# Attention written out as sixteen steps, a free-running ring of PSUM banks, and the maximum's terms on POOL

## The chip, the core and the metric

One core of a Trainium2 chip runs the whole kernel as one program. The metric is the time of one execution in device microseconds (us). TensorE is called PE here, VectorE DVE, ScalarE ACT, GpSimd POOL and SyncE SP; SP issues the DMAs of the attention.

## The reference, cut to what is computed

A macaron block on x of 4 x 1024 tokens with 128 features: half a routed feed-forward layer, causal attention with 16 heads of 8 features, half the same feed-forward layer again, each on a layer norm of x.

```python
    x = x + 0.5 * _L0_ffn_ref(_layernorm(x, axis=-1), ...)
    x = x + _L0_attn_ref(_layernorm(x, axis=-1), ...)
    x = x + 0.5 * _L0_ffn_ref(_layernorm(x, axis=-1), ...)
...
        scores = jnp.einsum('bhqd,bhkd->bhqk', q, k) * Hd ** (-0.5)
        scores = jnp.where(causal[None, None], scores, -jnp.inf)
        probs = jax.nn.softmax(scores, axis=-1)
        out = jnp.einsum('bhqk,bhkd->bhqd', probs, v)
        return out @ Wo + bo
```

The feed-forward layer sends each token to one of 8 experts (128 to 512 to 128 features), after a norm with the expert's own gain and shift.

## The kernel before

The program is a row of phases, each a block of five instruction streams (one for each engine) that ends with all engines meeting: setup, route, expert, qkv, attention, route, expert, last. The change touches the attention, and one line of the second route phase that reads its result.

The attention works through 16 groups, four for each of 4 batch rows; a group is four heads. It is a pipeline of steps. In step n the engines make the probabilities and the products of group n, and beside that the row maxima that group n + 1 will need. Ahead of step 0 stands a prologue that makes the maxima of group 0.

The row maxima need scores of their own. `fill` (kind "S") has PE compute a 128 x 512 block of scores into one of three PSUM banks, and `empty` has DVE reduce it to 4 maxima for each row. There are 36 such blocks in a group: 10 for the lower half of the queries (`low`) and 26 for the upper (`high`). Blocks on the diagonal get a mask added by one more matmul. When a half is done, DVE reduces the block maxima to the negated row maximum (`neg_max`), which is then split into three bfloat16 terms by four small operations (cast, subtract, cast, subtract; `split_max`). PE transposes the terms into a bank (kind "M", one for each half), DVE copies them out, and SP stores them to DRAM and loads them back as three more rows of the group's query operand (`move_max`). With these rows the scores of the main part come out of PE with the maximum already taken off.

The main part of a step has ten units `u`. In each, PE makes two pairs of scores (`score_pair`, two heads in a pair), ACT takes their exponentials (L1039), POOL zeroes what lies above the diagonal where the unit has such a block (units 0, 1, 2, 7, 8, 9; L1018), and PE multiplies the probabilities by the values (`products`, float32, L1202), one unit behind the scores. Units 0 to 2 are the lower half of the queries. ACT copies the finished halves out (L1044, L1046), and in the next step PE transposes them into ring banks (kind "E") and DVE divides by the row sums.

The ring's entries of a step are 36 S, 2 M and 2 E, 40 in all, dealt out four to a unit. Their order is `step_ring`: the M of the own group's upper half stands at place 5, the two E of the step before at 7 and 9. PE issues the first entry of a unit between its two score pairs, the second behind them, then the products of the unit before, then the rest. PE may fill a bank when DVE has emptied what was in it. The banks repeat with every step, so the last entry of a step takes bank 1, which is the bank of the entry two before it.

DVE does the four operations of a split one by one, each behind one ring entry. The split for the upper half of the own group begins with the step; that for the lower half of the next group begins when its 10 S entries are empty.

Each of the five engines runs the steps in a hardware loop `Fori(0, B)` with four steps in its body, so the loop is gone through four times and jumps back three times. Counts to wait for are worked out in registers from the loop's index. Since the loop has no special last step, step 15 also makes maxima for a 17th group, from operands loaded again from batch row 0, and step 0 has two E entries whose result goes to a spare place of `att`.

Of the kernel before, what the change touches and what calls it, by code (L numbers as in the profile page):

```python
# [6 lines left out]
F32 = mybir.dt.float32  # L7
# [6 lines left out]
B, T, D = 4, 1024, 128  # L14
# [195 lines left out]
def route_phase(nc, sh, f, a):  # L210
# [5 lines left out]
    with ExitStack() as ctx:  # L216
# [206 lines left out]
        def _(pe):  # L423

            def att_transposes(g):
                if g >= 2:
                    pe.wait_ge(attT_ready, g - 1)
                for j in range(4):
                    ins = nc.tensor.transpose(ps_att[g % 2][:, j * P:(j + 1) * P], sh.att[:, TB + 4 * g + j, :],
                                              sh.ident[:])  # L430
# [469 lines left out]
def attention_phase(nc, sh):  # L900

    low, high = maximum_units(0), maximum_units(1)  # L910
    prologue_ring = [("S", u) for u in low + high]
    prologue_ring.insert(len(low) + 8, ("M", 0))
    step_ring = list(prologue_ring)
    step_ring.insert(5, ("M", 1))
    step_ring.insert(7, ("E", 0))
    step_ring.insert(9, ("E", 1))
    NPRO, NRING = len(prologue_ring), len(step_ring)

    prologue_banks = [i % 3 for i in range(NPRO - 1)] + [1]
    step_banks = [i % 3 for i in range(NRING - 1)] + [1]  # L920
    assert prologue_banks[-4:] == step_banks[-4:] == [0, 1, 2, 1]

    def since(banks, i, before):

        line = before + banks[:i]
        return line[::-1].index(banks[i]) + 1 if banks[i] in line else None
# [11 lines left out]
    share = [(NRING * u // NU, NRING * (u + 1) // NU) for u in range(NU)]  # L938

    with ExitStack() as ctx:  # L940
# [5 lines left out]
        split_step, split_ready, neg_maxT_ready, rden_ready = sem("split_step"), sem("split_ready"), sem("neg_maxT_ready"), sem("rden_ready")  # L946
# [14 lines left out]
        ring_bank, o_bank, scores = sh.bank[0:3], sh.bank[3], sh.two_banks[2:4]  # L961
# [4 lines left out]
        def _(sp):  # L966
            def move_max(group, g, half):

                sp.wait_ge(neg_maxT_ready, group * 2 + half + 1)
# [9 lines left out]
            move_max(0, 0, 0)  # L979
            with sp.Fori(0, B) as b:  # L980
                for g in range(NG):
                    n = b * NG + g
                    move_max(n, g, 1)


                    if g < NG - 2:
                        load_ops(sp, sh, b, g + 2)
                    else:
                        load_ops(sp, sh, (b + 1) % B, g - (NG - 2))
                    move_max(n + 1, (g + 1) % NG, 0)  # L990
            for g in range(NG):
                sp.wait_ge(op_loaded[g], 16 * OP_LOADS * (B + (g < 2)))
# [320 lines left out]
```

## Time and profile before

| | |
|---|---|
| times of 3 runs | 949.95, 949.8, 945.92 us; median 949.8 us |
| the profiled execution, given as its span | 951.7 us |
| busy share of the span | PE 80%, DVE 68%, ACT 52%, POOL 34% |
| mean granted clock of PE | 0.882 |
| attention's prologue, from its first matmul to the first exponential | 232.7 to 259.4 us |
| steps 0 to 15, to the copy of the last half output | 259.4 to 767.3 us |

The profile is of one execution. A step is counted here from one start of ACT's copy L1046 to the next, which is the last ACT instruction of a step. A granted clock of 1.00 is 2.4 GHz, 0.50 is 1.2 GHz.

### The profile page before, as it was taken

Reading aid. Unit: us, or ns where it says so; the run is one execution under the profiler, and the core shown is the slowest. Engines: PE = TensorE matmul, PEld = TensorE weight load, DVE = VectorE, ACT = ScalarE, POOL = GpSimd, SP = SyncE. Lnnn points to the kernel's source line nnn. Section 1 sums busy time; section 2 is a strip of 40 time slices with the busy share of each in tenths; the row PEclk is TensorE's granted clock in tenths of the full one; section 3 lists DMA queues with packets and bytes.
Section 4 is the critical chain, followed back from the end, with each engine's and each line's share of the span. In section 5 each row is a group of like instructions: output and inputs, shape, how many; then the busy total and the mean of one; then the engine's idle time right before and its main releaser. Section 6 shows DMA issues by size and latency. Waiting matters only on the chain. (4 is left out here: it accounts for less than half of the span.)

```text
span 951.7 us, 20513 instructions
## 1 busy us (share of the span) xinstructions
PE 763.0 (80%) x5640; PEld 373.7 (39%) x5641; DVE 646.2 (68%) x1614; ACT 494.1 (52%) x747; POOL 325.5 (34%) x392
## 2 busy tenths in 40 slices
PE   2469996383999999799997999988999974499980
PEld 1247774251233323233332333333333352277760
DVE  7744343683977887588876887886888879643433
ACT  7744442481065565456754665565656648244430
POOL 6347774564111211121121112211221124477760
PEclk9769999596598998789988999998999997599995
DMA  9511111345011001101110111011001101211116
GB/s 286 174 50 51 51 51 37 89 137 178 21 38 37 17 25 36 28 19 32 38 37 5 37 38 27 18 33 38 22 21 34 38 2 45 64 51 51 52 42 179
DMA packets 52512, 53.02 MB, mean 56 GB/s; under 512 B 8685, under 2 KB 40593, under 8 KB 52288
## 3 DMA queue, kind: packets, MB, share of 16 engines
q1 hardware_dynamic: 47424, 41.54, 15.1%
q0 software_dynamic: 4992, 10.23, 4.0%
q8 instruction: 57, 0.93, 0.4%
q14 instruction: 39, 0.32, 0.1%
HBM read 33.63 MB, written 18.11 MB: 54 GB/s over the span
## 5 line engine op out<-in xcount | busy, mean ns | idle before, releaser
L1090 DVE TENSOR_REDUCE block_max<-psum 128x4 f32<-128x512 f32 x612 | 396.3, 686 | 92.5 <-PE psum L1158 61.3
L1039 ACT ACTIVATE a_probs<-psum 128x1024 f32<-128x1024 f32 (+1 forms) x320 | 287.4, 940 | 215.4 <-PE psum L1178 214.5
L1152 PE MATMUL psum<-k_op,q_op 64*128 64x128 bf16 (+2 forms) x1360 | 214.0, 277 | 43.7 <-PEq L705 16.2
L1018 POOL TENSOR_SCALAR_AFFINE_SELECT a_probs<-a_probs 128x512 f32<-128x512 f32 x128 | 80.1, 636 | 419.3 <-ACT a_probs L1039 419.3
L1152 PEld LDWEIGHTS psum<-k_op,q_op 64*128 64x128 bf16 x1360 | 86.2, 98 | 247.2 <-DVE block_max L1090 181.5
L1202 PE MATMUL psum<-a_probs,v_aug 128*32 128x512 f32 (+3 forms) x1536 | 166.7, 522 | 0.8
L1178 PE MATMUL psum<-q_op,k_op 64*128 64x512 bf16 (+3 forms) x768 | 139.3, 339 | 8.8 <-issue 8.8
L580 DVE TENSOR_TENSOR e_hid<-psum,b_bc 128x512 f32<-128x512 f32 x78 | 54.0, 692 | 89.3 <-PE psum L618 89.3
L544 POOL DMA_INDIRECT ys_dram<-e_yo,scatter_row x78 | 77.3, 991 | 36.5 <-issue 18.3
L535 POOL DMA_INDIRECT e_xg<-xn_dram,gather_row x78 | 76.5, 981 | 38.4 <-issue 18.3
L648 PE MATMUL psum<-w_sb,e_hT 128*128 x624 | 86.2, 281 | 3.0 <-ACT e_hT L565 3.0
L618 PE MATMUL psum<-w_sb,e_xT 128*128 x156 | 84.6, 625 | 1.6 <-issue 1.5
L648 PEld LDWEIGHTS psum<-w_sb,e_hT 128*128 128x128 f32 x624 | 75.6, 191 | 23.9 <-issue 22.8
L565 ACT ACTIVATE e_hT<-psum 128x512 f32<-128x512 f32 x78 | 46.6, 597 | 70.0 <-PE psum L628 70.0
L555 ACT ACTIVATE e_xT<-psum,cgbT 128x128 f32<-128x128 f32 x78 | 35.7, 458 | 62.2 <-PE psum L614 62.2
L1178 PEld LDWEIGHTS psum<-q_op,k_op 64*128 64x128 bf16 x768 | 44.6, 95 | 37.3 <-issue 33.3
L1158 PE MATMUL psum<-mask_qk,identb 128*128 128x512 bf16 x136 | 58.5, 430 | 0.0
L1202 PEld LDWEIGHTS psum<-a_probs,v_aug 128*32 128x32 f32 x1536 | 34.4, 110 | 42.5 <-issue 39.7
L594 DVE TENSOR_TENSOR e_yo<-psum,b_bc 128x128 f32<-128x128 f32 x78 | 22.8, 292 | 40.9 <-PE psum L648 40.9
L628 PE MATMUL psum<-ident,e_hid 128*128 128x128 f32 x312 | 48.3, 278 | 0.5
L87 POOL TENSOR_TENSOR norm_rstd<-norm_var_eps,neg_half 128x8 f32<-128x8 f32 (+1 forms) x24 | 34.8, 1452 | 37.7 <-DVE norm_var_eps L81 37.4
L95 ACT ACTIVATE y_sb<-x_sb,norm_shift,norm_rstd 128x128 f32<-128x128 f32 x80 | 32.1, 484 | 24.8 <-POOL norm_shift L88 23.1
(142 smaller groups left out, 675.4 us busy)
## 6 DMA issues: line engine op xcount, KB each, us to landing
xn_dram<-att_sb SPq DMA_DIRECT2D x8, 512.0 KB, 3.2
att_sb<-ys_dram SPq DMA_DIRECT2D x8, 512.0 KB, 6.2
q_op<-q_dram SPq DMA_DIRECT2D x36, 96.0 KB
k_op<-k_dram SPq DMA_DIRECT2D x36, 96.0 KB
q_op<-q_dram SPq DMA_DIRECT2D x108, 32.0 KB
k_op<-k_dram SPq DMA_DIRECT2D x108, 32.0 KB
q_dram<-q_parts SPq DMA_DIRECT2D x8, 384.0 KB, 2.9
k_dram<-q_parts SPq DMA_DIRECT2D x8, 384.0 KB, 3.5
```

The costliest lines, as they stand in the source:

```text
L535: nc.gpsimd.indirect_dma_start(xg[i % NX][:], None, sh.xn_dram, bass.IndirectOffsetOnAxis(ap=sh.gather_row[:, i:i + 1], axis=0)) \
L544: nc.gpsimd.indirect_dma_start(sh.ys_dram, bass.IndirectOffsetOnAxis(ap=sh.scatter_row[:, i:i + 1], axis=0), yo[i % NX][:], None).then_inc ...
L580: nc.vector.tensor_tensor(hid[k % 2][:], ps_h[k % 2][:], sh.b1bc[:, bass.ds(e * F, F)], ALU.add).then_inc(h_ready, 1)
L618: nc.tensor.matmul(ps_h[k % 2][:], xT[k % 2][:], sh.w1[:, bass.ds(e, 1), :].rearrange("p o f -> p (o f)"), start=True, stop=True).then_inc ...
L648: ins = nc.tensor.matmul(ps_o[k % 2][:, 0:D], hT[k % 2][:, c * P:(c + 1) * P], sh.w2[:, bass.ds(e[k], 1), c, :].rearrange("p o d -> p (o d)"),
L1018: nc.gpsimd.affine_select(out=block, in_=block, compare_op=ALU.is_ge, fill=0.0, base=0, pattern=[[0, 2], [0, 2], [1, P]], channel_multipli ...
L1039: nc.scalar.activation(probs[u % 2][:, pair, :, cols], scores[pair].rearrange("p (h q) -> p h q", q=QW)[:, :, cols], ACT.Exp, scale=SCALE) ...
L1090: nc.vector.tensor_reduce(places(what), bank.rearrange("p (a q) -> p a q", q=P), axis=AX.X, op=ALU.max).then_inc(ring_empty, 1)
L1152: ins = nc.tensor.matmul(bank[:, col:col + width * P], q_op[g][rows, h // 2, t * P:(t + 1) * P], k_op[g][rows, h // 2, j * P:(j + width) * ...
L1158: ins = nc.tensor.matmul(bank, sh.identb[:], sh.mask_qk[:].rearrange("p a q -> p (a q)"), start=False, stop=True)
L1178: ins = nc.tensor.matmul(scores[pair][:, col:col + width], k_op[g][rows, pair, kt * P:(kt + 1) * P], q_op[g][rows, pair, q0:q0 + width], s ...
L1202: ins = nc.tensor.matmul(o_bank[ADDED * h:ADDED * (h + 1), at:at + width], v_aug[g % 2][:, kt, h, :], probs[u % 2][:, h // 2, h % 2, col:c ...
```

## The change

Every engine's loop is written out: `for n in range(STEPS)` instead of the hardware loop, so all counts to wait for, and all addresses, are constants. The ring runs on freely: entry number `at`, counted from the beginning, takes bank `at % 3`, and may be filled when entry `at - 3` is empty. Step 15 has only three entries (M of the own upper half, and the two E), one beside each of its units 0, 1 and 2; step 0 has no E. Loads of operands stop with the last group that needs them. DVE keeps the reduce that makes the negated row maximum (`row_max`); the four operations of the split are done by POOL (`split_max`), each waiting for the one before, ahead of the masks of unit 0 (upper half, own group) and between the masks of units 2 and 7 (lower half, next group). The array `att` loses its spare place.

```diff
+    def step_entries(n):
+        if n == STEPS - 1:
+            return [("M", 1), ("E", 0), ("E", 1)]
+        return full_ring if n else [e for e in full_ring if e[0] != "E"]
...
         def _(pool):
...
+            def split_max(group, half):
...
+                def stepped(ins):
+                    split_steps[0] += 1
+                    ins.then_inc(split_step, 1)
+                    pool.wait_ge(split_step, split_steps[0])
+                pool.wait_ge(neg_max_ready, group * 2 + half + 1)
+                stepped(nc.gpsimd.tensor_copy(part(0), nm))
+                stepped(nc.gpsimd.tensor_tensor(rm, nm, part(0), ALU.subtract))
+                stepped(nc.gpsimd.tensor_copy(part(1), rm))
+                nc.gpsimd.tensor_tensor(part(2), rm, part(1), ALU.subtract).then_inc(split_ready, 1)
...
+            for n in range(STEPS):
+                split_max(n, 1)
+                for u in range(FIRST_HIGH):
+                    mask_unit(n, u)
+                if n + 1 < STEPS:
+                    split_max(n + 1, 0)
+                for u in range(FIRST_HIGH, NU):
+                    mask_unit(n, u)
...
+            def bank_for(at):
+
+                if at >= RING:
+                    pe.wait_ge(ring_empty, at - RING + 1)
+                return ring_bank[at % RING]
...
-            with pe.Fori(0, B) as b:
-                for g in range(NG):
-                    n = b * NG + g
...
+            for n in range(STEPS):
+                for u in range(NU):
+                    if u == 0:
+                        pe.wait_ge(neg_max_loaded[0], n * 32 + 32)
+                    if u == FIRST_HIGH:
+                        pe.wait_ge(neg_max_loaded[1], n * 32 + 32)
+                    beside = beside_unit(n, u)
+                    score_pair(n, u, 0)
+                    for i, entry in beside[0:1]:
+                        fill(entry, starts[n] + i, n + 1)
+                    score_pair(n, u, 1)
```

The first place is the start of a step on DVE. Before, each split operation stands behind one reduce of a ring entry (names: `a_neg_max` the row maximum, `a_split` the terms; an ISA or REGISTER_ALU row makes a count to wait for):

```order
L1073 TENSOR_REDUCE a_neg_max<-block_max 128x16
L1088 REGISTER_ALU
L1090 TENSOR_REDUCE block_max<-psum 128x2x2
L1076 ISA
L1078 CAST a_split<-a_neg_max 128x4x4
L1088 REGISTER_ALU
L1090 TENSOR_REDUCE block_max<-psum 128x2x2
L1076 REGISTER_ALU
L1080 TENSOR_TENSOR a_remain<-a_neg_max,a_split 128x16
```

With the change DVE has the same reduces with nothing between them, up to the copy of the transposed terms (L1096, before L1093):

```order
L1085 TENSOR_REDUCE a_neg_max<-block_max 128x16
L1091 TENSOR_REDUCE block_max<-psum 128x2x2 x4
L1091 TENSOR_REDUCE block_max<-psum 128x4
L1096 COPY a_neg_maxT<-psum 48x128
L1091 TENSOR_REDUCE block_max<-psum 128x4
```

What moved is the four operations of the split (two shown before), with the register work between them gone.

The second place is POOL in a step. Before, it has the masks of the probabilities and, at the step's end, the copy of the values for the step after the next:

```order
L1018 AFFINE_SELECT a_probs<-a_probs 128x4x128
L1014 ISA
L1018 AFFINE_SELECT a_probs<-a_probs 128x4x128 x2
L1014 ISA
L1018 AFFINE_SELECT a_probs<-a_probs 128x4x128
L1014 ISA
```

With the change, step 0 reads so on POOL:

```order
L1013 CAST a_split<-a_neg_max 128x4x4
L1014 TENSOR_TENSOR a_remain<-a_neg_max,a_split 128x16
L1015 CAST a_split<-a_remain 128x4x4
L1016 TENSOR_TENSOR a_split<-a_remain,a_split 128x4x4
L1025 AFFINE_SELECT a_probs<-a_probs 128x4x128 x4
L1013 CAST a_split<-a_neg_max 128x4x4
```

The split now stands in one queue with the masks, ahead of those of units 0 to 2.

The third place is PE at the end of the loop's body and in the last step. Before, the last products of a loop body are followed by the jump back:

```order
L1202 MATMUL psum<-a_probs,v_aug 32x256 [waits a_masked]
L1202 MATMUL psum<-a_probs,v_aug 32x256 x3
L1214 REGISTER_ALU
L1214 COMPARE_AND_BRANCH
L1166 MATMUL psum<-ident,o_sb 128x128 [waits a_o_low_read,a_ring_empty]
```

With the change, step 15 follows on step 14 without a jump, and begins so (L1195 the score pairs, L1167 the transpose of the split terms, L1173 an E entry):

```order
L1220 MATMUL psum<-a_probs,v_aug 32x256 [waits a_masked,a_probs_ready]
L1220 MATMUL psum<-a_probs,v_aug 32x256 x3
L1195 MATMUL psum<-q_op,k_op 128x512 [waits a_neg_max_loaded0]
L1195 MATMUL psum<-q_op,k_op 128x512
L1167 MATMUL psum<-identb,a_split 128x128 [waits a_split_ready,a_ring_empty]
L1195 MATMUL psum<-q_op,k_op 128x512 x2
L1195 MATMUL psum<-q_op,k_op 128x384 [waits a_probs_ready]
L1195 MATMUL psum<-q_op,k_op 128x128
L1195 MATMUL psum<-q_op,k_op 128x384
L1195 MATMUL psum<-q_op,k_op 128x128
L1173 MATMUL psum<-ident,o_sb 128x128 [waits a_o_low_read,a_ring_empty]
```

In step 15 the transpose of the terms has moved up from place 5 to behind the first score pair, and no S entry stands between the score pairs.

## Rows read from the trace of the kernel before

**Rows 1.** Windows, the prologue and step 0; PEclk is PE's granted clock

```profile
232.70:259.38 26.68, 24.40 (x95) 7.92 (x95) 23.41 (x43) 0.00 (x1) 9.52 (x3) 0.50 0.12 32
259.38:289.61 30.23, 29.37 (x241) 10.67 (x240) 24.57 (x53) 18.39 (x22) 5.01 (x8) 0.89 0.12 31
```

**Rows 2.** Windows, one for each of steps 1 to 15 (five of them)

```profile
core 0: us, PE busy (x) PEld busy (x) DVE busy (x) ACT busy (x) POOL busy (x), PEclk, DMA share, GB/s
289.61:321.77 32.16, 30.22 (x244) 11.28 (x242) 25.24 (x54) 18.77 (x23) 5.40 (x9) 0.89 0.10 29
321.77:351.11 29.34, 27.40 (x244) 10.27 (x242) 25.05 (x53) 18.77 (x22) 5.40 (x9) 1.00 0.11 30
...
383.21:419.42 36.21, 30.02 (x244) 11.07 (x246) 25.09 (x54) 19.10 (x23) 5.40 (x9) 0.86 0.10 27
...
512.93:549.54 36.61, 29.73 (x244) 10.91 (x246) 25.08 (x54) 19.10 (x22) 5.40 (x9) 0.86 0.10 26
...
640.68:676.23 35.55, 29.20 (x244) 10.91 (x246) 25.09 (x53) 19.10 (x22) 5.40 (x9) 0.90 0.11 27
...
736.47:767.27 30.80, 28.88 (x243) 10.72 (x240) 25.15 (x54) 18.77 (x22) 5.40 (x9) 0.94 0.11 30
sum 477.66, PE 435.01 PEld 161.81 DVE 377.30 ACT 282.55 POOL 81.02; mean PE 29.00 PEld 10.79 DVE 25.15 ACT 18.84 POOL 5.40
```

**Rows 3.** Timeline of PE at the first jump back

```profile
386.00 0.61 PE L1178 MATMUL psum<-q_op,k_op 64*128 64x512 bf16 x2 [2.86 <-issue]
389.15 0.39 PE L1152 MATMUL psum<-k_op,q_op 64*128 64x256 bf16 x1 [2.54 <-issue]
```

**Rows 4.** Timeline, start of the step at 321.77: DVE, POOL, PE

```profile
322.48 0.29 DVE L1073 TENSOR_REDUCE a_neg_max<-block_max 128x16 f32<-128x128 f32 x1
...
325.54 0.16 DVE L1084 TENSOR_TENSOR a_split<-a_remain,a_split 128x16 bf16<-128x16 f32 x1
...
324.36 0.64 POOL L1018 TENSOR_SCALAR_AFFINE_SELECT a_probs<-a_probs 128x512 f32<-128x512 f32 x1 [2.06 <-ACT a_probs L1039]
...
325.75 0.23 PE L1162 MATMUL psum<-identb,a_split 128*128 128x128 bf16 x1 [0.61 <-DVE a_split L1084]
326.04 1.06 PE L1202 MATMUL psum<-a_probs,v_aug 128*32 128x512 f32 x8
```

**Rows 5.** Waits: total us, times, longest us

```profile
PE psum L1162 <- DVE a_split L1084: 7.4, 12, 0.6
```

**Rows 6.** Timeline of DVE in the middle of that step

```profile
334.17 0.69 DVE L1090 TENSOR_REDUCE block_max<-psum 128x4 f32<-128x512 f32 x1
...
334.86 0.69 DVE L1090 TENSOR_REDUCE block_max<-psum 128x4 f32<-128x512 f32 x1
...
339.21 7.46 DVE L1090 TENSOR_REDUCE block_max<-psum 128x4 f32<-128x512 f32 x12 [0.40 <-PE psum L1152]
```

**Rows 7.** POOL's small operations: lines (busy us, mean ns), then timeline in the qkv phase

```profile
L88 POOL TENSOR_TENSOR norm_shift<-norm_neg_mean,norm_rstd 128x8 f32<-128x8 f32 (+1 forms) x24 | 5.0, 210 | 1.9
L126 POOL CAST identb<-ident 128x128 bf16<-128x128 f32 x1 | 0.3, 289 | 0.1
...
191.99 1.01 POOL L87 TENSOR_TENSOR norm_rstd<-norm_var_eps,neg_half 128x4 f32<-128x4 f32 x1 [3.27 <-DVE norm_var_eps L81]
193.08 0.20 POOL L88 TENSOR_TENSOR norm_shift<-norm_neg_mean,norm_rstd 128x4 f32<-128x4 f32 x1
```

**Rows 8.** Timeline of ACT in step 15

```profile
744.61 0.60 ACT L1039 ACTIVATE a_probs<-psum 128x512 f32<-128x512 f32 x1 [3.70 <-PE psum L1178]
...
758.08 1.94 ACT L1039 ACTIVATE a_probs<-psum 128x1024 f32<-128x1024 f32 x2 [0.55 <-PE psum L1178]
...
767.27 0.60 ACT L1046 ACTIVATE o_sb<-psum 128x512 f32<-128x512 f32 x1 [1.88 <-PE psum L1202]
```

**Rows 9.** Timeline of PE: first products of the step at 351.11

```profile
355.39 1.93 PE L1202 MATMUL psum<-a_probs,v_aug 128*32 128x512 f32 x8
```

**Rows 10.** Timeline of PE: an E entry in the step at 321.77

```profile
327.59 0.60 PE L1166 MATMUL psum<-ident,o_sb 128*128 128x128 f32 x4
```

**Rows 11.** The page's part 3: instruction fetches by DMA (packets, MB, share)

```profile
q8 instruction: 57, 0.93, 0.4%
```

More of the change, by code:

```diff
@@ new lines, in empty_all @@
+            def empty_all(entries, first, group):
+                seen = 0
+                for i, (kind, what) in enumerate(entries):
+                    if kind == "S":
+                        empty_scores(first + i, what)
+                        seen += 1
+                        if seen == len(low):
+                            dve.wait_ge(ring_empty, first + i + 1)
+                            row_max(0)
+                    elif kind == "M":
+                        empty_split(first + i, group - what, what)
+                    else:
+                        empty_out(first + i, group - 2, what)
@@ new lines, in fill_split, with fill_out @@
+            def fill_split(at, group, half):
+                bank = bank_for(at)
+                pe.wait_ge(split_ready, group * 2 + half + 1)
+                nc.tensor.transpose(bank.bitcast(BF16)[:, 0:P], split[:, half, :], sh.identb[:]).then_inc(ring_full, 1)
+            def fill_out(at, n, half):
+                bank = bank_for(at)
+                pe.wait_ge((o_low_read, o_high_read)[half], n + 2)
+                for j in range(HT):
+                    ins = nc.tensor.transpose(bank[:, j * P:(j + 1) * P],
+                                              sh.o_sb[:, half * QW + j * P:half * QW + (j + 1) * P], sh.ident[:])
+                ins.then_inc(ring_full, 1)
@@ L1160, in fill @@
+            def fill(entry, at, group):
+                kind, what = entry
+                if kind == "S":
+                    fill_scores(at, what, group)
                 elif kind == "M":
-                    pe.wait_ge(split_ready, group * 2 + what + 1)
-                    ins = nc.tensor.transpose(bank.bitcast(BF16)[:, 0:P], split[:, what, :], sh.identb[:])
-                else:
-                    pe.wait_ge((o_low_read, o_high_read)[what], n + 1)
-                    for j in range(HT):
-                        ins = nc.tensor.transpose(bank[:, j * P:(j + 1) * P],
-                                                  sh.o_sb[:, what * QW + j * P:what * QW + (j + 1) * P], sh.ident[:])
@@ L1244, in build @@
+            for half in range(2):
+                fill_out(starts[STEPS] + half, STEPS - 1, half)
 def build(nc, a, out):
```

307 lines of the change are left out of this document (132 added, 175 removed).

## Prediction

> **What bounds the kernel now.** I read the page first, for the share of each phase: the attention takes 535 of 951.7 us, and the rest of the program keeps its instructions. Windows over its parts come next: the prologue runs at a granted clock of 0.50 throughout, and step 0 at 0.89 [rows 1].
>
> Windows cut at ACT's last copy of each further step give 15 periods that sum to 477.66 us [rows 2]. They come in two kinds. Three are 36.21, 36.61 and 35.55 us: those that contain the loop's jump back. The other 12 share 477.66 - 108.37 = 369.29 us, 30.77 each. Within these 12, four have a granted clock of 1.00 and take 29.34 or 29.35 us; four take some 32.1 us at 0.89, four some 30.9 us at 0.94. So a step has a floor of 29.34 us as it is now written, a loss to the clock of 30.77 - 29.34 = 1.43 us on average, and at three places a loss to the loop.
>
> No engine is busy all of 29.34 us by more than a modelled matmul row can tell: PE shows 27.4, DVE 25.05, ACT 18.77 [rows 2]. The timeline of that step tells which one sets the pace where. In the middle DVE reduces 12 banks back to back, 7.46 / 12 = 0.62 us each [rows 6], and PE waits for banks. At the start it is the chain of PE: DVE makes the row maximum at 322.48, the last split operation comes at 325.54, PE waits 0.61 us for it before it can transpose the terms, and the products of unit 0, which stand behind that transpose, begin at 326.04 [rows 4]. From there PE is busy without a gap until the middle. What is late there is late for the step.
>
> **The change part by part.**
>
> *The loop.* At a jump back PE sits twice with no wait shown, 2.86 and then 2.54 us [rows 3], 5.4 us in all. The three periods exceed 30.77 by 108.37 - 92.31 = 16.1 us, 5.4 each: the same number from other rows. Written out there is no jump: **-16.1 us**. The price is code to fetch; it comes under the rivals. The register work between waits I cost at nothing, above and below: with it DVE still spaces its reduces by 0.62 us, so it is hidden behind the reduce before it.
>
> *The split's first half-step, start of a step.* PE's wait for the split is 7.4 us in 12 steps, 0.62 each [rows 5]; in the steps behind a jump it does not appear. With the change POOL can start when the row maximum ends, 322.48 + 0.29 = 322.77, say 322.85. Four operations on 128 x 16 have no row on POOL; the nearest are a two-input one on 128 x 8 at 0.21 us and a cast of 128 x 128 at 0.29, and a dependent pair has a gap of 193.08 - 193.00 = 0.08 [rows 7]. So the chain takes 4 x 0.21 + 3 x 0.08 = 1.1 us, with 0.29 instead 1.4, and ends at 323.9 to 324.3. POOL's mask of unit 0 stands behind it in the queue, and the products behind the mask. The mask begins at 324.36, when ACT releases it, and ends at 325.00 [rows 4], so it is not delayed. PE was ready for the transpose at 325.75 - 0.61 = 325.14 and no longer waits; the products may follow at once. Both ends of the price leave time to spare, so I take the whole **-7.4 us**. The bounds are 0, if the chain is slower than its rows (a rival below), and no more than this, since what PE did before 325.14 stays in its order.
>
> *The split's other half, in the middle.* There DVE sets the pace, and with a split operation behind it a reduce takes 334.86 - 334.17 = 0.69 instead of 0.62 us. Four of these in 15 steps: 0.27 x 15 = **-4.0 us**, and 0.3 in the prologue. POOL's four operations there stand ahead of no mask before unit 7's, and cost nothing.
>
> *The 17th group.* Step 15 took 30.80 us. Without its 36 S entries ACT is the engine with most to do: 18.77 us [rows 2], and the 1.88 us between the last exponential and the copy [rows 8]. Of ACT's other waits (3.70 at unit 2, some 0.55 in each middle unit [rows 8]) the middle ones are DVE's pace and go; some 2 us at units 2 and 3, from masks and products in PE's order, I let stay. The transpose of the terms now stands behind the first score pair: PE holds the second pair until DVE's row maximum and POOL's chain are done, at 323.9 or 2.2 us into a step, so ACT's second exponential starts some 2.9 us into the step instead of 1.5, and 1.4 us are lost. That makes 24.1 us at the upper clock. The step starts with little for PE to do, so I add 1.7 us for a low clock, and take 25.8, **-5.0 us**. Ends: 0 if PE stays at the lower clock, where two score pairs of 0.61 us [rows 3] and products of 1.93 [rows 9] outlast ACT's 1.94 in a unit; -8 if neither loss comes.
>
> *Step 0's two E entries* go: 0.60 us of PE each, in the stretch where PE sets the pace [rows 10]: **-1.2 us**.
>
> *The ring.* The old order gave the last entry a bank two entries old. PE's wait for it lies behind a score pair and shows no gap, so I cost it at 0. The loads that go were on SP's queue, where nothing waited for them: 0.
>
> *The clock.* In 8 of the 12 undisturbed steps the granted clock is below 1.00, for 1.5 or 2.8 us of lost time [rows 2]. The matmuls show where: the first products of the step at 351.11 take 1.93 us [rows 9] for 1.06 in the step at 1.00 [rows 4]. Up to there PE has had scores alone since the step began, 326.04 - 321.77 = 4.3 us, broken by waits. The change makes this thin stretch shorter by 0.6 us, and the steps' length changes, so falls should get fewer. By how much no row shows: between none fewer (0) and all gone (1.43 x 14 = 20 us). I take half, **-10 us**. The Trainium skill speaks against that: its page "TensorE: Matmul & The Clock Gate", section "A second HAM failure mode: psum-queue depth-cycling", says that short idle times of PE between groups of matmuls that cycle through PSUM banks are enough to make its clock swing between the two levels. The new ring still cycles through three banks and PE's fills still wait for DVE to empty them, so by the page all falls would remain and the sum below would be 34 us. The trace agrees half: four steps with the same ring ran at 1.00 throughout.
>
> The sum: 16.1 + 7.4 + 4.0 + 0.3 + 5.0 + 1.2 + 10 = 44 us, so 951.7 becomes 907.7 us for a profiled execution. The runs' median is 949.8, 1.9 below the profiled one, so I predict **906 us**.
>
> **Rivals.**
>
> *The clock falls as often as before.* For it: 8 of 12 steps, and the row maximum is still the first thing DVE does in a step, with PE waiting for banks behind it. Then 34 us: **916 us**. The opposite, no fall after step 0: **896 us**.
>
> *The wait at the start only changes its name.* If POOL's operations take over 0.42 us each, the chain ends after 324.7, and products of unit 0 wait for the mask instead of the split; at 0.57 the gain is gone. Rows of 0.21 and 0.29 speak against it. Without the 7.4 and the clock's 10: **923 us**.
>
> *Slower: POOL's split holds up the masks.* The dearest small operation in POOL's rows is a power on 128 x 4 at 1.01 us [rows 7]. At that price the chain ends at 322.85 + 4.04 + 0.24 = 327.13, the mask at 327.77, and products of unit 0 come 1.8 us later than now, 27 us in 15 steps, which eats the 26.6 us that the other terms give without 7.4 and 10. A longer thin stretch then costs the clock in all 15 steps, some 10 us more: **960 us**. It decides from about 0.83 us an operation. A power is another kind of work than a cast or a subtraction, so I give it little.
>
> *Slower: the code comes too late.* Written out, PE has four times the code of the loop's body. If every step stood as long for its code as a jump does, 5.4 us, 16 steps would lose 86 us: 906 + 86 = **992 us**. Against it: 57 fetches in this program [rows 11] but only three places with such gaps, and the steps between jumps run through new code without one. The Trainium skill has it so too: "Runtime: NRT & Kernel Launch", section "Instruction fetch mechanics", says that fetching runs ahead in sequence and that a taken jump is what breaks it.
>
> **How the numbers follow.** Chances: the forecast (falls of the clock about halved) 0.55; clock as before 0.22; clock never falls 0.08; the wait changes its name 0.08; masks held up 0.03; code too late 0.02; nothing happens 0.02. The range of 8 in 10 takes in the first three, most of them: 894 to 922 us; its ends are all or none of the clock's 20 us, with the last step between its bounds. Faster by over 0.5% (about what this kernel's runs can tell from no change: they span 0.4%): 0.93; within 0.5%: 0.02; slower: 0.05.
>
> **What would show it.** Right: no gap without a wait on PE of over 1 us in the steps; step periods of about 28.5 us at a granted clock of 1.00; hardly any wait of the terms' transpose for the split; POOL's four operations within 1.5 us and the mask of unit 0 no later after the step's start (324.36 - 321.77 = 2.6 us); step 15 at about 26 us. Wrong: split operations on POOL of over 0.4 us, products of unit 0 that wait for a mask, gaps on PE with no wait shown in the middle of steps, a clock that falls in most steps, a step 15 as long as the others.

## The result and the profile after

The changed kernel takes 891.1 us (median of 4 runs, 890.9 to 893.3) beside 949.3 us for the kernel before in the same comparison: a ratio of 0.9375, 95% interval 0.9333 to 0.9418. The prediction had the direction right and the size too small: 906 us, and a range that began at 894. The profiled execution has a span of 888.7 us (951.7 before).

Windows of the changed kernel, cut as [rows 1, 2]: the prologue, step 0, step 2, step 14 and step 15 (step 1 takes 28.33 us, the 11 others left out 28.14 or 28.15, each at 1.00).

```profile
core 0: us, PE busy (x) PEld busy (x) DVE busy (x) ACT busy (x) POOL busy (x), PEclk, DMA share, GB/s
231.32:256.43 25.11, 22.83 (x92) 7.33 (x95) 22.06 (x38) 0.00 (x1) 10.33 (x7) 0.50 0.12 34
256.43:283.31 26.88, 25.57 (x232) 9.39 (x233) 23.87 (x42) 18.28 (x22) 6.64 (x16) 0.97 0.12 34
311.64:339.78 28.14, 26.14 (x241) 10.06 (x242) 24.35 (x46) 18.77 (x22) 7.07 (x17) 1.00 0.12 33
649.41:677.56 28.15, 26.15 (x241) 10.04 (x240) 24.35 (x46) 18.77 (x22) 7.07 (x17) 1.00 0.01 3
677.56:703.24 25.68, 19.64 (x154) 5.71 (x153) 2.28 (x8) 18.41 (x23) 5.84 (x12) 0.87 0.01 2
```

The reader is to see one column first, PEclk: it is 1.00 from step 1 to step 14, where in [rows 2] it was below 1.00 in most steps. Then the lengths: a step is 28.15 us, where the shortest before was 29.34, and no step stands out for a jump. The 62.9 us divide so, each from a window here and its counterpart in [rows 1, 2]: ahead of the first score 1.4 (it came at 232.7 us and comes at 231.3), prologue 1.6, step 0 3.4, steps 1 to 14 52.6 (446.9 to 394.3), step 15 5.1, and 1.1 us back behind it.

The timeline at the start of the step at 367.93, by DVE, POOL and PE, answers to [rows 4]:

```profile
368.64 0.29 DVE L1085 TENSOR_REDUCE a_neg_max<-block_max 128x16 f32<-128x128 f32 x1
368.85 3.07 DVE L1091 TENSOR_REDUCE block_max<-psum 128x4 f32<-128x512 f32 x5
...
368.99 0.20 POOL L1013 CAST a_split<-a_neg_max 128x16 bf16<-128x16 f32 x1 [0.64 <-DVE a_neg_max L1085]
369.27 0.22 POOL L1014 TENSOR_TENSOR a_remain<-a_neg_max,a_split 128x16 f32<-128x16 f32 x1
...
369.84 0.22 POOL L1016 TENSOR_TENSOR a_split<-a_remain,a_split 128x16 bf16<-128x16 f32 x1
370.52 0.64 POOL L1025 TENSOR_SCALAR_AFFINE_SELECT a_probs<-a_probs 128x512 f32<-128x512 f32 x1 [0.47 <-ACT a_probs L1057]
...
371.16 0.23 PE L1167 MATMUL psum<-identb,a_split 128*128 128x128 bf16 x1
371.32 1.07 PE L1220 MATMUL psum<-a_probs,v_aug 128*32 128x512 f32 x8
```

POOL's four operations take 0.20 to 0.22 us and stand 0.28 us apart: 1.07 us in all, done at 370.06, ahead of the mask, which ACT releases. The transpose of the terms (L1167) comes at 371.16, just when the mask ends, and the products follow at 371.32. From here on such a place is counted from the end of ACT's copy (its start, where the windows are cut, and 0.60 us): the products start at **2.79 us**, where in [rows 4] they started at 326.04 - 322.37 = 3.67.

All that PE waits for in steps 1 to 14, by its waits:

```profile
PE psum L1154 <- DVE block_max L1091: 14.8, 43, 0.5
PE psum L1154 <- issue: 3.6, 14, 0.3
PE psum L1195 <- issue: 3.6, 14, 0.3
```

No row has the transpose wait for the split (7.4 us in [rows 5], one of its 12 waits in step 15), and no gap without a named wait is over 0.3 us ([rows 3] had 2.86 and 2.54). In the middle, DVE's reduces behind the row maximum are now as far apart as the others, 4.96 / 8 = 0.62 us ([rows 6]: 0.69):

```profile
378.78 4.96 DVE L1091 TENSOR_REDUCE block_max<-psum 128x4 f32<-128x512 f32 x8
...
384.18 7.46 DVE L1091 TENSOR_REDUCE block_max<-psum 128x4 f32<-128x512 f32 x12 [0.32 <-PE psum L1154]
```

The page counts 44 instruction fetches (57 in [rows 11]), though the program is longer.

### The profile page after: what moved, and what is told of

Read it like the earlier page. It is cut to its first block and busy times, and to the rows that moved or that the text cites. A ratio compares the mean times of both kernels' runs of the same rounds, so it can differ in the third digit from the quotient of the medians.

```text
span 888.7 us, 17371 instructions
## 1 busy us (share of the span) xinstructions
PE 708.4 (80%) x5497; PEld 356.5 (40%) x5544; DVE 609.6 (69%) x1440; ACT 492.4 (55%) x747; POOL 351.4 (40%) x518
## 5 line engine op out<-in xcount | busy, mean ns | idle before, releaser
L1091 DVE TENSOR_REDUCE block_max<-psum 128x4 f32<-128x512 f32 x576 | 364.3, 684 | 55.5 <-remote 20.0
L1154 PE MATMUL psum<-k_op,q_op 64*128 64x128 bf16 (+2 forms) x1280 | 195.9, 271 | 41.6 <-DVE block_max L1091 17.3
L1154 PEld LDWEIGHTS psum<-k_op,q_op 64*128 64x128 bf16 x1280 | 78.0, 95 | 211.4 <-DVE block_max L1091 169.8
L1220 PE MATMUL psum<-a_probs,v_aug 128*32 128x512 f32 (+3 forms) x1536 | 158.5, 501 | 2.0 <-ACT a_probs L1057 1.4
L1195 PE MATMUL psum<-q_op,k_op 64*128 64x512 bf16 (+3 forms) x768 | 133.4, 330 | 6.2 <-issue 3.8
L1195 PEld LDWEIGHTS psum<-q_op,k_op 64*128 64x128 bf16 x768 | 43.9, 94 | 35.6 <-issue 22.5
L594 DVE TENSOR_TENSOR e_yo<-psum,b_bc 128x128 f32<-128x128 f32 x78 | 22.7, 292 | 40.9 <-PE psum L648 40.9
L95 ACT ACTIVATE y_sb<-x_sb,norm_shift,norm_rstd 128x128 f32<-128x128 f32 x80 | 32.1, 483 | 26.1 <-POOL norm_shift L88 23.0
L628 PEld LDWEIGHTS psum<-ident,e_hid 128*128 128x128 f32 x312 | 36.0, 143 | 5.9 <-issue 2.8
```

The source lines that it names most:

```text
L628: ins = nc.tensor.transpose(ps_t[k % 2][:, c * P:(c + 1) * P], hid[k % 2][:, c * P:(c + 1) * P], sh.ident[:])
L1091: nc.vector.tensor_reduce(places(unit), ring_bank[at % RING].rearrange("p (a q) -> p a q", q=P), axis=AX.X, op=ALU.max).then_inc(ring_empt ...
L1154: ins = nc.tensor.matmul(bank[:, col:col + width * P], q_op[g][rows, h // 2, t * P:(t + 1) * P], k_op[g][rows, h // 2, j * P:(j + width) * ...
L1195: ins = nc.tensor.matmul(scores[pair][:, col:col + width], k_op[g][rows, pair, kt * P:(kt + 1) * P], q_op[g][rows, pair, q0:q0 + width], s ...
L1220: ins = nc.tensor.matmul(o_bank[ADDED * h:ADDED * (h + 1), at:at + width], v_aug[g % 2][:, kt, h, :], probs[u % 2][:, h // 2, h % 2, col:c ...
```

## The experiments

In the expectations a step's start is the end of ACT's copy, and a fall is a step with a granted clock under 1.00. All times are medians; ratios are to the kernel before, run beside each. Falls are counted in one traced execution of each kernel. The diffs show the lines that carry the edit.

### The loop and the split, each alone

**Split back on DVE, all else as changed** (e1). POOL's calls of `split_max` go, and DVE does one operation behind each of four ring entries, as before:

```diff
-                split_max(n, 1)
...
+                    if steps:
+                        split_on_dve(*steps.pop(0))
```

> The changed kernel with both splits put back on DVE, one operation behind each of four ring entries as before; steps written out, free ring, no 17th group. Theory A (the clock stopped falling because PE no longer waits for the split at the start of a step): the split's wait comes back, 0.76 us a step, and with it the clock's falls in about two steps of three, 1.43 us a step on average, so 891 + 11 + 20 = 922 us, granted clock under 1.00 in 8 to 10 of steps 1 to 14. Theory B (the falls came with the jumps back, which shift the steps against each other and leave PE idle): only the split's own 11 us come back, 902 us, every step at 1.00 and equal in length, about 28.9 us.

923.4 us, ratio 0.972 (0.968 to 0.976). Windows of step 2, without a fall, and of step 9, with one; steps 1 to 3 are of the first kind, steps 4 to 14 of the second:

```profile
312.30:341.60 29.30, 26.45 (x241) 10.09 (x242) 25.13 (x54) 18.77 (x22) 5.40 (x9) 1.00 0.12 31
524.83:555.55 30.72, 27.89 (x241) 10.47 (x242) 25.14 (x54) 18.77 (x23) 5.40 (x9) 0.94 0.12 30
```

And the start of a step, DVE and PE:

```profile
464.12 0.28 DVE L1084 TENSOR_REDUCE a_neg_max<-block_max 128x16 f32<-128x128 f32 x1
...
467.18 0.16 DVE L1102 TENSOR_TENSOR a_split<-a_remain,a_split 128x16 bf16<-128x16 f32 x1
...
467.49 0.27 PE L1191 MATMUL psum<-identb,a_split 128*128 128x128 bf16 x1 [0.71 <-DVE a_split L1102]
...
467.72 1.08 PE L1244 MATMUL psum<-a_probs,v_aug 128*32 128x512 f32 x4
```

The written-out program has falls in 11 of 14 steps when the split is on DVE. PE waits 0.71 us for the last split operation, and the products start at 467.72 - 464.01 = 3.71 us. Theory B, that the jumps make the falls, has fallen; theory A's 922 us is met, with 11 falls where it had 8 to 10.

**Loop, banks and 17th group as before, split on POOL** (e2):

```diff
+                    split_max(b * NG + g, 1)
                     for u in range(NU):
+                        if u == FIRST_HIGH:
+                            split_max(b * NG + g + 1, 0)
...
-                    steps = [(own, 1, k) for k in range(1, 5)]
+                    steps = []
```

> The kernel before with its hardware loop, its banks and its 17th group, but the maximum's terms split on POOL. Theory A (the wait for the split makes the clock fall): 949 - 11 - 20 = 918 us, granted clock 1.00 in the steps that hold no jump back, three jumps of 5.4 us still there. Theory B (the jumps make the falls): 949 - 11 = 938 us, granted clock under 1.00 in about 8 of the 12 steps without a jump.

921.8 us, ratio 0.970 (0.966 to 0.974). Windows of a step with a jump and the step behind it, and the two gaps of PE in that jump:

```profile
371.21:406.75 35.54, 28.61 (x242) 10.75 (x246) 24.55 (x46) 19.09 (x22) 7.07 (x17) 0.90 0.10 27
406.75:434.97 28.22, 26.33 (x241) 10.12 (x242) 24.25 (x45) 18.77 (x22) 7.07 (x17) 1.00 0.12 32
```

```profile
374.12 0.39 PE L1200 MATMUL psum<-q_op,k_op 64*128 64x512 bf16 x2 [2.99 <-issue]
377.39 0.39 PE L1174 MATMUL psum<-k_op,q_op 64*128 64x256 bf16 x1 [2.87 <-issue]
```

All 12 steps without a jump run at 1.00 in 28.2 to 28.3 us. The jumps stay: 2.99 + 2.87 us with no wait shown, and with the fall that follows the gaps, 35.54 + 36.92 + 35.63 - 3 x 28.2 = 23.5 us for three. So where the split is done decides the clock of the ordinary steps, and the loop its jumps. That agrees with the Trainium skill, "Runtime: NRT & Kernel Launch", section "Instruction fetch mechanics": straight code is fetched ahead, and a taken jump breaks that. The rows show the gaps at the jumps, but not that a fetch fills them.

### The ring and the last step

**The old order of banks** (e3):

```diff
+    bank_of = [b for c in counts for b in ([i % 3 for i in range(c - 1)] + [1] if c > 3 else [i % 3 for i in range(c)])]
...
-                return ring_bank[at % RING]
+                return ring_bank[bank_of[at]]
```

> The changed kernel with the old order of banks: each step begins at bank 0 again and its last entry takes bank 1, two entries after that bank was last used. The prediction's step (the ring is worth nothing): 891 us, within 2. Rival: the last entry's wait for a bank two entries old thins PE's row at the end of a step and lets the clock fall again: 0.6 us of wait in 15 steps plus up to 20 us of clock, 900 to 920 us.

892.9 us, ratio 0.939 (0.936 to 0.942). Windows of the prologue and of step 2:

```profile
232.18:258.12 25.94, 23.41 (x93) 7.78 (x95) 22.80 (x39) 0.00 (x0) 10.34 (x7) 0.50 0.11 33
314.19:342.33 28.14, 26.23 (x241) 10.04 (x242) 24.35 (x46) 18.76 (x22) 7.08 (x17) 1.00 0.12 33
```

Steps 1 to 14 are the same to 0.01 us and at 1.00. The free ring is worth 25.94 - 25.11 = 0.8 us, once, in the prologue. Two steps differ by their clock: step 0 takes 27.75 us here at a granted 0.92 (26.88 at 0.97 in the changed kernel), and step 15 takes 23.94 us at 0.93 (25.68 at 0.87). Whether the order of banks has a part in that was not tried.

**The 17th group kept** (e4):

```diff
     def step_entries(n):
-        if n == STEPS - 1:
-            return [("M", 1), ("E", 0), ("E", 1)]
         return full_ring if n else [e for e in full_ring if e[0] != "E"]
...
+                group = min(group, STEPS - 1)
```

> The changed kernel with a full last step: 36 more score entries, their reduces, a row maximum and its split for a 17th group (made from the operands of the 16th, so no load is needed, and not stored). If a step with the group takes what steps 2 to 14 take, the last step goes from 25.7 to 28.15 + 0.3 us and the clock stays at 1.00 in it: 891 + 2.5 = 894 us. Rival: without this work the last step was held by its own wait for the terms and a low clock, so that the group is hidden, 891 us; or the prediction's term of 5.0 us belongs to the group alone, 896 us.

893.1 us, ratio 0.940 (0.937 to 0.943). The window of the last step:

```profile
675.06:703.20 28.14, 26.14 (x240) 10.07 (x240) 24.35 (x46) 18.77 (x22) 6.67 (x16) 1.00 0.01 3
```

The whole time can't be told from the changed kernel's; the step can: 28.14 us, as every other, against 25.68, so leaving the group out is worth 2.5 us, net of what step 15 loses without it (its PEclk is 0.87 in the changed kernel, 1.00 here). With the 23.94 us of e3, which leaves the group out too, it would be 4.2 us.

**The last step's transpose one place later** (e8). In the changed kernel PE holds the second score pair of step 15 until POOL is done, and ACT stands behind it. The timelines of PE and ACT there:

```profile
679.83 0.22 PE L1167 MATMUL psum<-identb,a_split 128*128 128x128 bf16 x1 [2.02 <-POOL a_split L1016]
```

```profile
680.41 2.85 ACT L1057 ACTIVATE a_probs<-psum 128x1024 f32<-128x1024 f32 x3 [1.34 <-PE psum L1195]
```

```diff
         if n == STEPS - 1:
-            return list(enumerate(entries))[u:u + 1]
+            return [[(None, None), (0, entries[0])], [(1, entries[1])], [(2, entries[2])]][u] if u < 3 else []
...
+                        if entry:
+                            fill(entry, starts[n] + i, n + 1)
```

> The changed kernel, but in the last step the transpose of the terms stands behind the second score pair of unit 0 and not behind the first. In the changed kernel PE holds the second pair there for 2.02 us, the second exponential begins 2.25 us after the step's start (0.80 in all other steps), and the clock falls for 6.8 us. Theory F (that wait costs the last step its 1.4 us and the fall): last step 25.7 - 1.4 = 24.3 us, or 23 us without the fall, and 889 us in all. Rival (the last step ends with ACT's and POOL's work on units 1 to 3 in any case): 891 us, the same.

889.4 us, ratio 0.939 (0.935 to 0.943), which is not told apart from the changed kernel by its time. ACT's timeline and the window of step 15:

```profile
678.89 1.93 ACT L1057 ACTIVATE a_probs<-psum 128x1024 f32<-128x1024 f32 x2
```

```profile
678.40:701.02 22.62, 16.76 (x154) 5.08 (x151) 2.28 (x8) 18.40 (x22) 5.84 (x12) 1.00 0.01 3
```

ACT does both exponentials one right behind the other, the clock does not fall, and the last step is 25.68 - 22.62 = 3.06 us shorter. ACT's wait of 1.34 is gone, and the rest, 1.7, is what I put down to the clock: in e3 the same last step as in the changed kernel, with less time at the low clock, took 25.68 - 23.94 = 1.7 us less. It is the shortest span of the traced executions (886.7 us).

### Is it the late products that make the clock fall?

**Split on DVE, but the terms' transpose behind the products** (e5), against e1:

```diff
-    full_ring.insert(5, ("M", 1))
+    full_ring.insert(6, ("M", 1))
```

> The kernel of run e1_dve_split (written out, both splits on DVE) with the transpose of the terms one ring entry later, so that it stands behind the products of unit 0 and not ahead of them. There the transpose came 3.48 us after a step's start and the products at 3.71, while their mask had ended at 2.64. Theory A (what matters is that the first products come late): products at 2.8 to 2.9 us, no fall of the clock, steps of 29.3 - 0.8 = 28.5 us, about 896 us. Rival C (DVE's eight more operations a step starve PE of banks and let the clock fall): products early, but falls as in e1_dve_split and 28.5 + 1.43 us a step, about 913 us. Rival D (the later transpose makes something else late): 920 us.

894.4 us, ratio 0.944 (0.938 to 0.949). PE at the start of a step, and the window of that step:

```profile
402.63 1.07 PE L1244 MATMUL psum<-a_probs,v_aug 128*32 128x512 f32 x8
...
403.63 0.23 PE L1191 MATMUL psum<-identb,a_split 128*128 128x128 bf16 x1
```

```profile
398.78:427.14 28.36, 26.99 (x244) 10.02 (x242) 25.22 (x54) 18.78 (x23) 5.40 (x9) 1.00 0.12 32
```

With all DVE operations of run e1, and no fall in any of steps 1 to 14. The products start at 402.63 - 399.38 = 3.25 us, not at 2.8 to 2.9: a score block with its mask stands in the transpose's old place and takes PE longer. One entry's place is worth 29 of the 32 us between e1 and the changed kernel. One of the 14 steps took 29.61 us, since PE waited 1.5 us for a DMA in it, and its clock was 1.00 as well.

**Mask of unit 0 ahead of the split on POOL** (e6):

```diff
             for n in range(STEPS):
+                if n < STEPS - 1:
+                    mask_unit(n, 0)
                 split_max(n, 1)
-                for u in range(FIRST_HIGH):
+                for u in range(n < STEPS - 1, FIRST_HIGH):
                     mask_unit(n, u)
```

> The changed kernel with POOL's queue in another order in steps 0 to 14: the mask of unit 0 first, then the split of the row maximum. DVE does no more than in the changed kernel. The chain then runs from 2.64 to about 3.8 us after a step's start, the transpose comes at 3.85 and the products at about 4.0 in place of 2.79. Theory A: 1.2 us more a step, and the clock falls again in most steps for 1.43 us: 30.8 us a step, 891 + 37 = 928 us. Rival C (it is DVE's operations that make the falls): 1.2 us a step alone, 891 + 17 = 908 us, clock 1.00. Rival E (a late start is made up before the step's end): 891 to 895 us.

927.8 us, ratio 0.978 (0.973 to 0.984). POOL and PE at the start of a step, and its window:

```profile
410.46 0.64 POOL L1025 TENSOR_SCALAR_AFFINE_SELECT a_probs<-a_probs 128x512 f32<-128x512 f32 x1 [2.17 <-ACT a_probs L1059]
...
411.88 0.22 POOL L1016 TENSOR_TENSOR a_split<-a_remain,a_split 128x16 bf16<-128x16 f32 x1
...
412.25 0.26 PE L1169 MATMUL psum<-identb,a_split 128*128 128x128 bf16 x1 [1.09 <-POOL a_split L1016]
...
412.49 1.08 PE L1222 MATMUL psum<-a_probs,v_aug 128*32 128x512 f32 x4
```

```profile
407.87:438.58 30.71, 28.39 (x244) 10.39 (x242) 24.46 (x45) 18.76 (x22) 7.01 (x17) 0.94 0.10 29
```

The terms are late by POOL alone, PE waits 1.09 us, the products start at 4.02 us, and each of 14 steps has a fall, with no operation of the split on DVE. Rivals C and E are out.

**POOL's chain longer: first three operations twice** (e7), **three times** (e11, with `range(1 + 2 * half)`):

```diff
-                stepped(nc.gpsimd.tensor_copy(part(0), nm))
-                stepped(nc.gpsimd.tensor_tensor(rm, nm, part(0), ALU.subtract))
-                stepped(nc.gpsimd.tensor_copy(part(1), rm))
+                for _ in range(1 + half):
+                    stepped(nc.gpsimd.tensor_copy(part(0), nm))
+                    stepped(nc.gpsimd.tensor_tensor(rm, nm, part(0), ALU.subtract))
+                    stepped(nc.gpsimd.tensor_copy(part(1), rm))
```

> The changed kernel with the first three of POOL's four split operations done twice for the second half's maximum (the result is the same), so that the chain at a step's start is 3 x 0.28 = 0.84 us longer. It then ends about 2.4 us after the step's start in place of 1.5, the mask of unit 0 begins at 2.4 in place of 2.0, and the products start at about 3.2 in place of 2.79: the prediction's rival of masks held up by POOL, at half its price. 0.4 us a step: 891 + 6 = 897 us if 3.2 us is still early enough for the clock to stay at 1.00, 917 us if it falls again; the steps so far show no fall with products at 2.79 and falls with products at 3.68. If the mask has slack that the rows don't show: 891 us.

895.6 us, ratio 0.945 (0.940 to 0.950). A window of a step:

```profile
513.92:542.32 28.40, 26.98 (x244) 10.09 (x242) 24.36 (x46) 18.77 (x23) 7.63 (x20) 1.00 0.11 32
```

> As the kernel with POOL's first three split operations done twice, but three times (the result is the same): POOL's chain at a step's start is then 6 x 0.28 = 1.7 us longer than in the changed kernel and ends 3.15 us after the step's start, the mask of unit 0 ends at 3.8 and the products start at 3.9. The transpose of the terms is ready at 3.2, ahead of the mask, so it is POOL's mask that holds the products and no wait for the terms. Theory A (late products, whatever makes them late): 28.15 + 1.1 + 1.43 = 30.7 us a step, 891 + 36 = 927 us, a fall in nearly every step. Rival G (it is the wait of the terms' transpose alone that lets the clock fall): 29.25 us a step, clock 1.00, 907 us.

929.5 us, ratio 0.976 (0.969 to 0.982). POOL and PE at the start of a step, and its window:

```profile
412.17 0.22 POOL L1017 TENSOR_TENSOR a_split<-a_remain,a_split 128x16 bf16<-128x16 f32 x1
412.35 0.64 POOL L1026 TENSOR_SCALAR_AFFINE_SELECT a_probs<-a_probs 128x512 f32<-128x512 f32 x1
412.54 0.22 PE L1168 MATMUL psum<-identb,a_split 128*128 128x128 bf16 x1 [0.62 <-POOL a_split L1017]
...
413.08 1.93 PE L1221 MATMUL psum<-a_probs,v_aug 128*32 128x512 f32 x8 [0.33 <-ACT a_probs L1058]
```

```profile
408.63:439.34 30.71, 27.76 (x241) 10.54 (x242) 24.48 (x46) 18.77 (x23) 8.25 (x23) 0.94 0.10 29
```

With the chain twice as long the mask is 0.30 us late, the products start at 3.04 us, the step grows by 0.25 us and the clock stays. With the chain three times as long the mask ends at 3.76 us, the products start at 413.08 - 409.23 = 3.85, and all 14 steps have a fall. Here the mask is what holds the products: the transpose was through (412.76) when it ended (412.99). But rival G is not out by this run, though it was 907 us for it: PE has its wait for the terms here too, 0.62 us, as in the kernel before (0.61). So a late start is followed by falls whether DVE or POOL causes it; whether it is the late products or the wait of PE ahead of them, the two runs do not tell. Nor do all executions have 14 falls: three of e11's four took 929.1 to 930.4 us, one 922.3.

### The two halves of the split

**Only the middle split on DVE** (e9), **only the one at the start** (e10): as e1, with one half each.

> The changed kernel with only the first half's split (the one in the middle of a step) put back on DVE, one operation behind each of four reduces; the split at the step's start stays on POOL. The prediction's term: 4 x 0.07 = 0.27 us a step, 28.4 us, products of unit 0 still at 2.79 us and no fall: 891 + 4 = 895 us. Rival C (any operation among DVE's reduces makes the clock fall): falls back in most steps, 914 us. Rival E (DVE has slack in the middle that the rows don't show): 891 us.

893.9 us, ratio 0.939 (0.935 to 0.944). The window of a step:

```profile
398.66:427.03 28.37, 26.31 (x241) 10.06 (x242) 24.58 (x50) 18.77 (x23) 6.24 (x13) 1.00 0.11 32
```

> The changed kernel with only the second half's split (the one at a step's start) put back on DVE; the one in the middle stays on POOL. By the run with both on DVE (29.30 us without a fall) and by 0.27 us for the middle, the start's part is 1.15 - 0.27 = 0.88 us a step, where the prediction's term was 0.62 in 12 steps of 15, 0.5 on average. Theory A: products at 3.7 us, falls in most steps, 28.15 + 0.88 + 1.43 = 30.5 us, 891 + 14 x 2.3 = 923 us, or less by 1.43 us for each step without a fall. The prediction's size of the term: 28.65 us where no fall is.

903.8 us, ratio 0.951 (0.946 to 0.957). PE at the start of step 5, the window of that step, and that of step 13, the only one of steps 1 to 14 with a fall:

```profile
403.26 0.22 PE L1196 MATMUL psum<-identb,a_split 128*128 128x128 bf16 x1 [0.70 <-DVE a_split L1104]
...
403.50 1.07 PE L1249 MATMUL psum<-a_probs,v_aug 128*32 128x512 f32 x8
```

```profile
399.19:428.26 29.07, 26.27 (x241) 10.08 (x242) 24.90 (x50) 18.77 (x23) 6.24 (x13) 1.00 0.11 31
631.76:662.37 30.61, 27.82 (x241) 10.63 (x242) 25.00 (x50) 18.77 (x22) 6.24 (x13) 0.94 0.11 30
```

The middle is worth 28.37 - 28.15 = 0.22 us a step, the start 29.07 - 28.15 = 0.92; together 1.14, and e1 has 29.30 - 28.15 = 1.15. But theory A as I had it did not hold whole: the products start at 403.50 - 399.79 = 3.71 us, as in e1, and there is one fall where e1 has 11. PE's wait of 0.70 us doesn't make the falls by itself either: it stands in steps 1 to 12, which have none. So I tried whether the step's length matters.

**As e10, a longer step** by one more row maximum on DVE in its middle (e12b), against e10:

```diff
                         if seen == len(low):
                             dve.wait_ge(ring_empty, first + i + 1)
+                            nc.vector.tensor_reduce(spare[:], sh.block_max[:, :, 0:HT, 0:HT],
+                                                    axis=AX.X, op=ALU.max, negate=True)
                             row_max(0)
```

> The kernel of run e10_dve_start, in which products at 3.71 us were followed by one fall in 14 steps where the kernel with both splits on DVE had 11, with one row maximum more on DVE in the middle of each step (the first half's, made a second time into a spare tile; the result is the same). The start of a step stays as it is, the step becomes some 0.22 us longer: 29.07 to 29.3 us, as with both splits on DVE. Theory P (with products that late, the length of a step decides how often a fall comes, since that sets where each step stands against the stretches in which the clock is granted): falls in most steps, as in the run with both on DVE, 920 us. Rival C' (it is split operations among the reduces of the middle, beside a late start, that make the falls): at most two falls, 904 + 3 = 907 us.

923.0 us, ratio 0.973 (0.966 to 0.980). The same rows:

```profile
408.97 0.22 PE L1199 MATMUL psum<-identb,a_split 128*128 128x128 bf16 x1 [0.70 <-DVE a_split L1105]
...
409.25 1.08 PE L1252 MATMUL psum<-a_probs,v_aug 128*32 128x512 f32 x4
```

```profile
404.89:435.62 30.73, 27.77 (x241) 10.54 (x242) 25.06 (x50) 18.77 (x22) 6.25 (x13) 0.94 0.10 29
558.48:589.19 30.71, 27.79 (x241) 10.56 (x242) 25.08 (x51) 18.77 (x22) 6.25 (x13) 0.94 0.11 29
```

An operation of 0.22 us in the middle of a step, nothing changed at its start (409.25 - 405.49 = 3.76), and all 14 steps have a fall: 19 us for 16 operations. It is no accident of one execution: the four runs of e10 took 902.0 to 907.0 us, those of e12b 922.5 to 924.2. The step grew by less than was expected, though: the reduces behind the row maximum begin 0.26 us after the first of the two (418.06 to 418.32), where in e10 they began 0.14 us after the one (410.82 to 410.96), so 0.12 us, and steps with a fall are 30.72 for 30.61. Rival C' is out as I had it, with split operations; that any more work of DVE there does it, and not the length, this run can't tell. Theory P fits, and is argued and not shown.

All kernels side by side, steps 1 to 14, those with a jump left out, from the traced execution of each:

| kernel | products start, us | steps with a fall | step without, us | step with, us |
|---|---|---|---|---|
| changed, e3, e4, e8 | 2.79 | 0 of 14 each | 28.15 | |
| e9 | 2.79 (once 3.03) | 0 of 14 | 28.37 | |
| e2 (loop) | 2.79 | 0 of 11 | 28.2 | |
| e7 | 3.04 (once 3.26) | 0 of 14 | 28.40 | |
| e5 | 3.25 | 0 of 14 | 28.36 | |
| before (loop) | 3.68 to 3.73 | 7 of 11 | 29.35 | 30.9, 32.1 |
| e10 | 3.71 to 3.73 | 1 of 14 | 29.07 | 30.61 |
| e1 | 3.71 to 3.75 | 11 of 14 | 29.30 | 30.72 |
| e12b | 3.71 to 3.76 | 14 of 14 | | 30.72 |
| e11 | 3.85 | 14 of 14 | | 30.72 |
| e6 | 4.02 | 14 of 14 | | 30.72 |

Three things go together in this table. Every kernel with falls has late products, a wait of PE for the terms of 0.6 to 1.1 us ahead of them, and steps that take 29 us or more even where the clock does not fall (as far as such steps were seen). Every kernel without falls has none of the three, but for the one long step of e5. No run has late products without the wait, or early ones in steps that are all long. So it is shown that a start without the split's delay keeps the clock at 1.00; which of the three counts for most is open.

## Why the prediction was off, step by step

**The clock: the step that failed.** "I take half, -10 us." It was all: no fall in steps 1 to 14. In the 11 of these steps that never held a jump, before took 30.77 us on average and 29.35 without a fall, so 1.42 x 11 = 15.6 us came from the clock there, and more in the three with a jump. What I had in hand was right in direction (a shorter thin stretch ahead of the first products, fewer falls), but I treated 0.6 us less of it as a matter of degree. The traces show a boundary: with products at 3.26 us and earlier no step fell, at some 3.7 us between 1 and 14 of 14 did, at 3.85 and later all. What else changed with the products' start is open, as said under the table. The rival with no fall, 896 us, was the better forecast, and I gave it 0.08. The Trainium skill's rule that I weighed against it, "TensorE: Matmul & The Clock Gate", section "A second HAM failure mode: psum-queue depth-cycling", foretold, as I applied it, that the falls stay, since the ring still cycles through three banks and PE's fills still wait for DVE (14.8 us in 43 waits above). Here the trace disagrees: with just that ring, in the new order and in the old one (e3), the clock is 1.00 for 14 steps on end.

**The split at the start of a step** was mis-sized: 7.4 us over 15 steps, 0.49 each, measured 0.92 (e10), 12.9 us over 14 steps. I took PE's shown wait as all of it ("no more than this"). But the products don't start 0.61 us earlier, they start 0.88 earlier (3.67 to 2.79). PE comes to the transpose at 2.63 us and not at 2.77; I put that down to DVE's reduces, which with no operation between them empty PE's banks earlier. And the products start 0.16 us behind the start of the transpose, where it was 0.29; why, no row shows. POOL's chain was right: 1.1 us predicted, 1.07 measured, and the mask not delayed.

**The split in the middle**: 0.27 us a step predicted, 0.22 measured (e9).

**The loop**: 5.4 us for each jump predicted from PE's gaps; e2 has 5.86 of gaps and 7.8 in all, since the clock falls behind the gap as well. In the prediction that part lay in the clock's term.

**Step 15**: 25.8 us predicted, 25.68 measured. The 24.1 us without a low clock hold: e8 takes the wait away too and has 22.62, where 24.1 - 1.4 is 22.7. That the 1.7 us for a low clock came out is in part luck: in e3 the same last step took 23.94 us. And the sum counted some of this term twice, since the split's two terms are also in step 15's own: one of the 12 waits of [rows 5] is that step's (0.6 us of wait, and 0.27 for the middle).

**Step 0's E entries**: 1.2 us predicted; step 0 takes 26.88 us, 1.27 less than steps 2 to 14. It gained 3.35 in all; the rest has the split's gain in it and less loss to the clock (granted 0.97, [rows 1]: 0.89), which no run here parts. What sets when the clock rises there was not tried.

**The ring** was costed at 0 and is 0 in the steps; in the prologue it gives 0.8 us, and the split another 25.77 - 25.11 = 0.7 (window of e9's prologue and the changed kernel's), where I had 0.3.

In sum the prediction's terms for steps 1 to 14 came to 36.7 us and 52.6 were measured. Of the 15.9 missing, 7.8 are the clock's in the 11 ordinary steps (15.6, less the 0.71 a step that I took), 4.8 the split's there (29.35 - 28.15 = 1.20 a step for 0.76), and 3.4 lie in the three steps with a jump, where both come together. Prologue, step 0 and what lies ahead make up another 4 us, less 1.1 behind step 15.

## What to carry to other kernels

Where the granted clock falls in some periods of a repeating pipeline and not in others, look at when the first dense work of a period starts, and move what stands ahead of it: here one small transpose that waited, moved by one ring entry (e5), was worth nearly as much as moving eight operations a step to another engine (29 of 32 us). Price such a change with both outcomes, all falls and none, rather than with half. And when a wait goes, the gain is read from how much earlier the work behind it can start (the next releaser's time), not from the length of the wait that the profile names.

## What the runs showed of the hardware

With products at some 3.7 us, one more operation of 0.22 us in the middle of a step turned 1 fall in 14 steps into 14 (e10, e12b), 19 us in all. And steps with a fall come to the same length, 30.72 us, in four kernels whose starts differ by 0.3 us (e1, e6, e11, e12b): in these four, once one step has a fall, all that follow have one too, where in e10 the step behind the fall has none. That the length of the step decides it, by where each step comes to stand against the stretches of granted clock, is a reading that fits and that no run shows; the cause stays open.

POOL does a cast or a subtraction of 128 x 16 in 0.20 to 0.22 us and a dependent one follows 0.07 to 0.08 us later, in the step shown above. On DVE the two casts of this size differ: in e1 the first takes 0.16 us, and the second, which runs beside POOL's mask and ends with it (466.67 and 466.64), takes 0.39.
